# Attention over 32 units in a software pipeline: low output tiles, own last queries and values dealt out anew over the slot

## The edit

The places of the banks in a slot get names (`PLACE`), in a new order. The low output tiles of unit U-1 now end slot U, where those of U-2 stood near the start of slot U before. The last queries (`q0`) of unit U are projected in its own slot, between its second and third score tile, where they ended slot U-1 before. The value projections of an even slot, all at its end before, stand among the score tiles. The weighted values of the high half come behind score tile 5 and those of the low half behind tile 3. ScalarE rounds the low half of unit U-1's probabilities behind two exponentials of slot U, where it did so at the end of slot U-1; GpSimd takes their rests first in slot U, and the rests of the query and key weights for U+1 behind that. VectorE scales the output weights, which GpSimd did. The load of `wqk_raw` is issued behind the 32 moves of a slot instead of ahead of them. The starts, the batch boundary and the last slot are fitted to this.

```diff
@@ -198,24 +198,30 @@
-        OUT_LOW, PV_HIGH, PV_LOW, PROJ, V_PAIR = 0, 4, 5, [7, 9, 11, 13], 14
-        OUT_HIGH = [6, 8, 10, 12]
+        SECOND_Q1, SECOND_K1, SECOND_K0 = range(16, 19)
+            "q0 z1 v0 z0 o4 o5 v1 v2 v3 o6 Q1 K1 K0 o7 o0 o1 o2 o3",
+            "q0 z1 z0 o4 o5 o6 Q1 K1 K0 o7 o0 o1 o2 o3")]
+        ROUND = [{name: k for k, name in enumerate([n for n in place if n[0] != "o"])} for place in PLACE]
         K0, K1, Q1, Q0 = range(4)
         def first_of(U, par):
-            return 16 * U - 2 * (1 - par)
-        def bank_of(par, place):
-            return ps_x[(place - 2 * (1 - par)) % 4][:, :]
+        def bank_of(par, name):
+            return ps_x[(2 * par + 1 + PLACE[par][name]) % 4][:, :]
-        SLOT_32 = SLOT_31 + 14
+        OUT_31 = ["q0", "z1", "z0"] + [f"o{t}" for t in (4, 5, 6, 7, 0, 1, 2, 3)]
+        SLOT_32 = SLOT_31 + len(OUT_31)
         BANKS_ALL = SLOT_32 + 10
...
-            def slot(U, head=None, wo_head=None, pair=None):
-                if head is not None:
-                    load_qk(U + 2, head)
+            def slot(U, head=None, wo_head=None, pair=None, between=lambda: None):
                 if wo_head is not None:
                     load_wo(U, wo_head)
-                move_probs(U, 1)
-                move_probs(U, 0)
                 if pair is not None:
                     load_wv(*pair)
+                between()
+                move_probs(U, 1)
+                if head is None:
+                    move_probs(U, 0)
+                else:
+                    move_probs(U, 0, before_last=lambda: sp.wait_ge(wqk_split, U + 2))
+                    load_qk(U + 2, head, waited=True)
             sp.dma_start(cT[:, :, :], c_T).then_inc(cT_loaded, 16)
...
@@ -534,21 +555,21 @@
                 nc.gpsimd.tensor_tensor(flat(wqk_lo), flat(wqk_raw), flat(wqk_hi).bitcast(F32), ALU.subtract) \
                   .then_inc(wqk_split, 1)
-            def split_wv(pair):
+            def split_wv(pair, projected=None):
                 pool.wait_ge(wv_loaded, 16 * pair + 16)
+                if projected is not None:
+                    pool.wait_ge(bank_filled, projected)
                 round_to(flat(wv_hi), flat(wv_raw)).then_inc(wv_rounded, 1)
                 pool.wait_ge(wv_rounded, pair + 1)
                 nc.gpsimd.tensor_tensor(flat(wv_lo), flat(wv_raw), flat(wv_hi).bitcast(F32), ALU.subtract) \
                   .then_inc(wv_split, 1)
-            def split_wo(u, b, out_before):
-                pool.wait_ge(wo_loaded, 16 * (u + 1))
-                pool.wait_ge(ga_loaded, 16 * (b + 1))
-                nc.gpsimd.tensor_tensor(wo_raw[:, :], wo_raw[:, :], ga_row[:, :], ALU.mult).then_inc(wo_scaled, 1)
+            def split_wo(u, out_before):
+                pool.wait_ge(wo_scaled, u + 1)
                 if out_before is not None:
                     pool.wait_ge(bank_filled, out_before)
-                pool.wait_ge(wo_scaled, u + 1)
                 round_to(wo_hi[:, None, :], wo_raw[:, None, :]).then_inc(wo_rounded, 1)
                 pool.wait_ge(wo_rounded, u + 1)
                 nc.gpsimd.tensor_tensor(wo_lo[:, :], wo_raw[:, :], wo_hi[:, :].bitcast(F32),
@@ -560,13 +581,14 @@
                     nc.gpsimd.tensor_tensor(p_part(pT_lo, g, part), p_part(pT_lo, g, part).bitcast(F32),
                                             p_part(pT_hi, g, part).bitcast(F32), ALU.subtract).then_inc(p_lo_done, 1)
-            def slot(U, par, b=0, b_wo=None, pair=None):
-                split_qk(U + 1, first_of(U - 1, 1 - par) + PROJ[Q0] + 1)
-                split_wo(U - 1, b if b_wo is None else b_wo, first_of(U, par) + OUT_LOW + 4)
+            def slot(U, par, pair=None):
+                at = first_of(U, par)
+                split_probs(U - 1, 0)
+                split_qk(U + 1, at + PLACE[par]["q0"] + 1)
                 if pair is not None:
-                    split_wv(pair)
+                    split_wv(pair, at + PLACE[0]["v3"] + 1)
                 split_probs(U, 1)
-                split_probs(U, 0)
+                split_wo(U, at + PLACE[par]["o3"] + 1)
...
@@ -714,33 +735,40 @@
             def slot(U, par, has_next=True):
                 at = first_of(U, par)
-                place = lambda k: (at + k, bank_of(par, k))
-                def proj(k):
-                    n, bank = place(PROJ[k])
-                    proj_round(n, k, bank)
+                use = lambda name: at + PLACE[par][name]
+                def proj(name, k):
+                    proj_round(use(name), k, bank_of(par, name))
+                def z(g):
+                    z_round(use(f"z{g}"), g, bank_of(par, f"z{g}"))
+                def v(k):
+                    if par == 0:
+                        v_round(use(f"v{k}"), k, bank_of(par, f"v{k}"), use("z0" if k == 0 else f"v{k}") + 1)
                 softmax_exp(U, par, 7)
                 softmax_exp(U, par, 6)
+                proj("q0", Q0)
+                p_round(U - 1, 0)
                 softmax_exp(U, par, 5)
+                z(1)
                 softmax_exp(U, par, 4)
-                z_round(at + PV_HIGH, 1, bank_of(par, PV_HIGH))
+                v(0)
+                z(0)
                 softmax_exp(U, par, 3)
+                v(1)
                 softmax_exp(U, par, 2)
-                z_round(at + PV_LOW, 0, bank_of(par, PV_LOW))
                 softmax_exp(U, par, 1)
+                v(2)
+                v(3)
                 softmax_exp(U, par, 0)
                 if not has_next:
                     return
-                proj(K0)
-                proj(K1)
-                proj(Q1)
+                proj("Q1", Q1)
+                proj("K1", K1)
+                proj("K0", K0)
                 p_round(U, 1)
-                proj(Q0)
...
@@ -991,66 +1017,74 @@
                 v.scalar_tensor_tensor(out=acc[:, t], in0=bank, scalar=rinv[:, par, t:t + 1], in1=acc[:, t],
                                        op0=ALU.mult, op1=ALU.add).then_inc(bank_emptied, 1)
-            def slot(U, par, low_out=True, has_next=True, low_ready=lambda: None, high_ready=lambda: None):
+            def scale_wo(u, b):
+                dve.wait_ge(wo_loaded, 16 * (u + 1))
+                dve.wait_ge(ga_loaded, 16 * (b + 1))
+                v.tensor_tensor(wo_raw[:, :], wo_raw[:, :], ga_row[:, :], ALU.mult).then_inc(wo_scaled, 1)
+            def slot(U, par, b=0, has_next=True, high_ready=lambda: None, low_ready=lambda: None, after_high=lambda: None,
+                     after_low=lambda: None):
                 at = first_of(U, par)
                 halves = rounded_before(U, par)
                 M = lambda i: row_max(U, i)
                 T = lambda i: turn(U, i)
-                def low(t):
-                    if low_out:
-                        add_out(U - 2, par, t, at + OUT_LOW + t, bank_of(par, OUT_LOW + t))
-                def high(t, place):
-                    add_out(U - 1, 1 - par, TPG + t, at + place, bank_of(par, place))
-                def proj(k):
-                    proj_rest(at + PROJ[k], halves + 2 + k, k, bank_of(par, PROJ[k]))
+                rounded = lambda name: halves + ROUND[par][name]
+                def out(t):
+                    name = f"o{t}"
+                    place = PLACE[par][name] if has_next else OUT_31.index(name)
+                    add_out(U - 1, 1 - par, t, at + place, ps_x[(2 * par + 1 + place) % 4][:, :])
+                def proj(name, k):
+                    proj_rest(at + PLACE[par][name], rounded(name), k, bank_of(par, name))
+                def z(g):
+                    z_rest(U - 1, 1 - par, rounded(f"z{g}"), g, bank_of(par, f"z{g}"))
+                def values(k):
+                    if par == 0:
+                        v_rest(rounded(f"v{k}"), k, bank_of(par, f"v{k}"))
                 M(7)
                 M(6)
                 T(7)
-                for t in range(TPG):
-                    low(t)
-                low_ready()
+                proj("q0", Q0)
                 T(6)
                 M(5)
                 M(4)
+                z(1)
+                values(0)
                 T(5)
-                z_rest(U - 1, 1 - par, halves, 1, bank_of(par, PV_HIGH))
+                T(4)
+                z(0)
                 M(3)
                 M(2)
-                T(4)
-                z_rest(U - 1, 1 - par, halves + 1, 0, bank_of(par, PV_LOW))
+                high_ready()
+                out(4)
+                T(3)
+                out(5)
+                values(1)
+                T(2)
                 M(1)
                 M(0)
-                T(3)
-                if not has_next:
-                    for t in range(2):
-                        high(t, 6 + t)
-                    T(2)
-                    T(1)
-                    T(0)
-                    for t in range(2, TPG):
-                        high(t, 6 + t)
-                    for t in range(TPG):
```

(248 more changed lines are left out.)

6 lines of the change are left out of this document (removed).

## What the kernel has to compute

```python
k = jnp.einsum('ihd,bpd->biph', W_K, x)
q = jnp.einsum('ihd,bpd->biph', W_Q, x)
v = jnp.einsum('ihd,bpd->biph', W_V, x)
scores = jnp.einsum('biph,biqh->biqp', k, q)
...
attn = jax.nn.softmax(masked / jnp.sqrt(jnp.float32(d_head)), axis=-1)
z = jnp.einsum('biqp,biph->biqh', attn, v)
z_flat = jnp.transpose(z, (0, 2, 1, 3)).reshape(b, pos, -1)
out = jnp.einsum('df,bqf->bqd', W_O, z_flat)
```

## The kernel as it stood

| | before |
|---|---|
| median of 3 runs | 1887.48 us (1886.49 to 1888.64) |
| profiled execution | 1884.81 us, span 1883.0 us |
| TensorE busy | 1729.8 us (92%) |
| VectorE busy | 1052.4 us (56%) |
| GpSimd busy | 805.2 us (43%) |
| ScalarE busy | 666.7 us (35%) |
| mean granted clock of TensorE | 0.958 |

### One profiled run, no edit

One profiled execution on the slowest core, in us unless ns is written; L12 is line 12 of the kernel. 1 busy time (PEld: TensorE's weight loads), 2 busy tenths in 40 slices (PEclk: granted clock), 3 DMA queues, 4 the chain that ended last, 5 costly groups with the idle time before them and its releaser, 6 DMA issues.

```text
span 1883.0 us, 25840 instructions
## 1 busy us (share of the span) xinstructions
PE 1729.8 (92%) x8544; PEld 1457.7 (77%) x8544; DVE 1052.4 (56%) x1780; ACT 666.7 (35%) x1329; POOL 805.2 (43%) x581
## 2 busy tenths in 40 slices
PE   6988898988989889898998989889799999999998
PEld 3677797877978778687887878778666788888886
DVE  5755666557665576565656655576755333333335
ACT  5443343433434333434343434434552111111111
POOL 2156554465544655445565445654732202211200
PEclk8999999999999999898999989999998999999999
DMA  7644335443454456444433444335510000000002
GB/s 257 209 103 103 95 100 125 109 106 87 108 123 110 108 174 184 113 119 109 107 95 100 109 117 107 102 84 146 146 45 34 6 29 34 33 0 33 0 0 89
DMA packets 80626, 181.71 MB, mean 96 GB/s; under 512 B 18855, under 2 KB 18855, under 8 KB 79550
## 3 DMA queue, kind: packets, MB, share of 16 engines
q1 hardware_dynamic: 80574, 181.04, 35.0%
HBM read 69.81 MB, written 10.50 MB: 43 GB/s over the span
## 4 chain that ended last, share of the span: by engine, by line
PE 51%; SPq 21%; DVE 13%; issue 6%; ACT 5%; DMA 3%; DVEq 0%; ACTq 0%
SPq L374 21%; PE ps_x L1328 10%; PE ps_x L1329 10%; PE ps_x L1330 10%; PE ps_s L1328 5%; PE ps_s L1397 5%; PE ps_s L1330 5%; PE ps_s L1329 5%; DVE nmax L967 3%; DVE acc L991 2%; DMA pT_lo<-turned 2%; DVE turned L977 2%; DVE ps_s L965 1%; ACT pT_hi L708 1%; ACT probs L702 1%
## 5 line engine op out<-in xcount | busy, mean ns | idle before, releaser
L560 POOL TENSOR_TENSOR pT_lo<-pT_lo,pT_hi 128x512 fp32r<-128x512 f32 (+2 forms) x320 | 365.9, 1178 | 584.1 <-ACT pT_hi L708 584.0
L702 ACT ACTIVATE probs<-ps_s,nmax 128x1024 f32<-128x1024 f32 (+7 forms) x256 | 189.4, 740 | 325.5 <-DVE nmax L967 320.3
L708 ACT ACTIVATE pT_hi<-pT_lo 128x512 fp32r<-128x512 f32 (+2 forms) x320 | 159.9, 575 | 222.4 <-DMA pT_lo<-turned 222.4
L977 DVE STREAM_TRANSPOSE turned<-probs 128x1024 f32<-128x1024 f32 (+7 forms) x256 | 193.7, 767 | 76.4 <-ACT probs L702 76.0
L1397 PE MATMUL ps_s<-k_hi,q_hi 128*128 128x384 f32 (+5 forms) x384 | 125.5, 384 | 108.6 <-ACT probs L702 104.8
L1328 PE MATMUL ps_x<-hT_hi,wqk_hi 128*128 128x512 f32 x512 | 200.1, 391 | 2.4 <-DVE hT_lo L914 2.4
L1329 PE MATMUL ps_x<-hT_lo,wqk_hi 128*128 128x512 f32 x512 | 199.5, 390 | 0.0
L1330 PE MATMUL ps_x<-hT_hi,wqk_lo 128*128 128x512 f32 x512 | 199.4, 389 | 0.0
L967 DVE TENSOR_REDUCE nmax<-ps_s 128x1 f32<-128x1024 f32 (+7 forms) x256 | 194.1, 758 | 8.7
L991 DVE SCALAR_TENSOR_TENSOR acc<-ps_x,rinv,acc 128x512 f32<-128x512 f32 x256 | 177.4, 726 | 0.0
L1397 PEld LDWEIGHTS ps_s<-k_hi,q_hi 128*128 128x128 f32 x384 | 77.5, 211 | 125.7 <-ACT probs L702 108.9
(11 more groups left out here) (171 smaller groups left out, 4098.5 us busy)
## 6 DMA issues: line engine op xcount, KB each, us to landing
pT_lo<-turned SPq DMA_DIRECT2D x512, 128.0 KB, 2.3
pT_lo<-turned SPq DMA_DIRECT2D x512, 64.0 KB, 2.0
wqk_raw<-w_attn SPq DMA_DIRECT2D x32, 512.0 KB, 3.5
wf_land<-w_routed SPq DMA_DIRECT2D x6, 1538.0 KB
wv_raw<-w_attn SPq DMA_DIRECT2D x16, 512.0 KB, 3.6
wo_raw<-w_attn SPq DMA_DIRECT2D x32, 256.0 KB, 3.0
wmod_a<-w_mod SPq DMA_DIRECT2D x4, 1024.0 KB, 10.9
acc<-x_in SPq DMA_DIRECT2D x4, 1024.0 KB, 6.9
```

What stands on the lines that cost most here:

```text
L560: nc.gpsimd.tensor_tensor(p_part(pT_lo, g, part), p_part(pT_lo, g, part).bitcast(F32), p_part(pT_hi, g, part).bitcast(F32), ALU.subtract). ...
L702: nc_act.activation(probs_tile(i).rearrange("p (a n) -> p a n", n=n), score_tile(i), ACT.Exp, bias=nmax[:, i:i + 1], accum_out=rsum[:, par ...
L708: nc_act.activation(p_part(pT_hi, g, part), p_part(pT_lo, g, part).bitcast(F32), ACT.Copy) \
L977: v.transpose(turned[g][:, :, 0:i + 1, i % TPG, :].rearrange("p c j i -> p j c i"), probs_tile(i).rearrange("p (j c k) -> p j c k", c=4, k ...
```

## Timing with the edit

Run time went down by 7.0%.

The kernel after takes 1756.1 us (1753.28 to 1758.9, 4 runs), against 1888.06 us: a ratio of 0.930, interval 0.9283 to 0.9318. That is 132 us less. The forecast was 1772 us, 1745 to 1825.

A forecast was written before the change was run, and what follows sets the result against it. The prediction took TensorE's wait for a ScalarE exponential as the bound: 104.8 us plus 21 x 2.3 us of low clock, 153 us at most. It counted three quarters, 115 us, giving 1772 us, range 1745 to 1825.

The forecast's parts named there:

- What bounds the kernel: In the attention, TensorE's third score tile of a slot waits for an exponential of ScalarE: 104.8 us over 21 waits.
- That a gap costs more than its idle time: After a TensorE gap the clock is low; 6.8 busy us then lose about 2.3 us, counted for 21 gaps.
- Three quarters of the bound: The share of the 153 us upper bound that the prediction counted as gain: 115 us, giving 1772 us.
- upper bound of 153 us: Most the change could gain on TensorE: 104.8 us of waits plus 21 x 2.3 us of low clock.
- small waits where an odd slot meets an even one: High half's splits, GpSimd's new order and the last four output tiles should keep small waits there; no separate size given.
- When the low values are wanted, and that they are there: TensorE needs them 13 to 16 us into the slot; low half lands about 7 in, splits take about 6 more.
- Why the wait goes: On ScalarE, two exponentials and the last query rounding go ahead of the low half's rounding, against the 104.8 us wait.
- GpSimd's new order only as a risk: Named as tight between odd and even slots; the slower case had 15 x 3 us waiting for GpSimd's rests, slower 0.07.

## Afterwards

### Why the prediction was right, and which of its steps was not

**What bounds the kernel: right.** The prediction said that TensorE loses 104.8 us by waiting for an exponential that stands, in ScalarE's order, behind the rounding of the late low half of the probabilities. After the change this wait is 7.3 us, and the new kernel with nothing but that rounding put back ahead of the exponentials takes 1867.25 us instead of 1756.1, with 85.2 us of the same wait.

**That a gap costs more than its idle time: right for one gap, the number of gaps wrong.** The prediction put 2.3 us of low clock to each of 21 gaps, 48 us. TensorE's busy time, for the same matmuls, fell by only 34.6 us, from 1729.8 to 1695.2. The trace before shows why: the 104.8 us are 15 long waits, of 5.8 to 9.3 us, one in each pair of slots, and six short ones of 0.15 to 2.9 us. Fifteen gaps at 2.3 us are 34.5 us. The granted clock from 300 to 500 us is 1.00 after, where it was 0.64 and 0.67 in the ten microseconds behind a gap. The Trainium skill, TensorE: Matmul & The Clock Gate, Part 1, says that the clock has two levels, 1.2 and 2.4 GHz, the lower one after idling; the traces agree, as matmuls of 512 columns start 0.43 us apart behind a gap and 0.23 us apart otherwise.

**Three quarters of the bound: too careful, and the miss above hid part of it.** The prediction took three quarters of its upper bound of 153 us, as it expected small waits where an odd slot meets an even one: the high half's splits, the new order of GpSimd and four output tiles in a row looked tight. None of them shows: from 300 to 500 us TensorE has no idle time. With 15 gaps the bound is 104.8 plus 34.5, 139 us, and the gain of 132 is 95% of it. Three quarters of 139 would have given about 1783 us, so that 1772 came as near to 1756 as it did is in part luck.

**When the low values are wanted, and that they are there: right, within a microsecond.** The prediction had TensorE want them 13 to 16 us into a slot, and the low half land 7 us in, with 6 us of splits behind it. In the new kernel it lands 7.9 us into an even slot (one with value projections) and its last rest is made 13.1 us in; TensorE comes to the low values 15.5 us in, and 12.6 us in in an odd slot, without a wait. Nor are the value projections among the score tiles needed as cover: with all of them back at the end of the slot TensorE comes to the low values 12.6 us into an even slot too, and the new kernel took 1757.48 us against 1756.1.

**Why the wait goes: only half seen.** The prediction's reason was that two exponentials stand ahead of the low half's rounding. It named GpSimd's new order only as a risk. By itself ScalarE's move of that rounding gains nothing: the kernel before with it alone took 1894.12 us. TensorE's wait for the exponential fell to 20.5 us, but it then waited 62.3 us for the rests of the output weights, which GpSimd made behind the low half and behind the query and key weights. These waits came in both slots of a pair, with the low clock behind each, so TensorE's idle time fell by 14.5 us and its busy time rose by 23.7; and SyncE, which reloads those weights ahead of its moves, started the moves 18.4 us into an odd slot instead of 16.4. The main cause of the measured outcome is that none of three engines keeps what TensorE wants early behind the late low half any more: ScalarE its exponentials, GpSimd its splits of weights, and SyncE its moves, which stood behind a load that waits for such a split. With these three orders changed, and TensorE's and VectorE's as before, the kernel took 1807.34 us, 4.2% less than before out of the 7.0 in all; with the scaling of the output weights on VectorE also, 1792.46 us, 5.0% less. The prediction had no term for this scaling, which brought about 15 us. The rest, about 36 us, comes with TensorE's and VectorE's order and the batch boundary.

**What stays open.** Which part of TensorE's order brings the last 36 us, the low output tiles at the end or the last queries in their own slot, was not tried; both put work of TensorE in other places at once. That the batch boundary is some 6 us of it (a wait of 10.4 us there against 4.7) is read from traces, not shown by a run. GpSimd's and SyncE's new orders were only tried on top of ScalarE's, in the old kernel; what they bring without it, or what undoing them in the new kernel costs, was not tried.

### What to carry to other kernels

Where engines run their lists in order and a late piece of data passes through several of them, look at what each of them keeps behind it. Taking the piece out of one list moves the wait to the next list; here one line of ScalarE's was worth nothing alone in the old kernel and 111 us in the new one, where the other engines' orders had been changed too. So cost a reordering on every engine that handles the late piece, and undo a part in the new kernel as well as doing it alone in the old one, for here the two answers were 111 us and nothing. And price a removed gap of TensorE with the low clock behind it, by the number of long gaps and not of all waits: 94.4 us less idling came with 34.6 us less busy time, 2.3 us for each of 15 gaps.

An option that no run here tried: SyncE needs about 20.2 us to issue the 32 moves of a unit, and that is most of what makes the low half late. The Trainium skill, Trainium Kernel Development and Optimization, Key Constraints, says that issuing from several engines at once saves only the sequencer's issue time, and that time is what this chain is made of.

### What the runs showed of the hardware

A product of two 128x512 float32 tensors, the scaling of the output weights, took 1.29 us on GpSimd and, in the new kernel, 0.68 us on VectorE (medians of 32). The Trainium skill, GPSIMD Engine Reference, Engine selection, has GpSimd about twice as slow in operations with two inputs, and the rows agree at 1.9 times. Moving it to VectorE took 15 us from the kernel that had GpSimd's chain still late in even slots; 15 such slots at 1.29 us are 19, by estimate.

VectorE's 0.68 us are not to be had everywhere. In the kernel with the three orders changed and the scaling moved, the product took 0.65 us in an odd slot and 1.87 us in an even one, where it started while GpSimd was splitting the value weights, and ended 0.55 us behind that split (timelines of the two engines):

```profile
415.92 0.65 DVE L1001 TENSOR_TENSOR wo_raw<-wo_raw,ga_row 128x512 f32<-128x512 f32 x1
447.11 1.87 DVE L1001 TENSOR_TENSOR wo_raw<-wo_raw,ga_row 128x512 f32<-128x512 f32 x1
...
446.03 2.40 POOL L549 TENSOR_TENSOR wv_lo<-wv_raw,wv_hi 128x1024 fp32r<-128x1024 f32 x1
```

All five even slots from 300 to 600 us show this. So when work moves from GpSimd to VectorE, look at what GpSimd does at that moment.

Not every gap of TensorE had a low clock behind it. With the three orders changed and the scaling left on GpSimd, waits of 0.2 to 1.5 us come in each pair of slots from 300 to 600 us, and the granted clock is 1.00 throughout; with ScalarE's rounding moved alone, gaps of 2.1 and 3.3 us have 0.69 and 0.66 in the five microseconds around and behind them.
